# Issuing the first two loads of the memory matrices from inside the coefficient stage

## The diff under test

The loop body that issues a tile's eight loads becomes a function. It is called for tiles 0 and 1 ahead of the `endphase()` that closes the coefficient stage, where before it was called behind it. These two calls get waits of their own: the VectorE count after the last piece of `sigT` and its row sum (`sigT_v`), and the ScalarE count after the last reader of `qT` on that engine (`b0_e`). Tiles 2 to 7 are loaded as before. `memtok` is allocated a few lines later, in the same order as before.

```diff
--- before.py
+++ after.py
@@ -729,16 +729,13 @@
                     inc=sdbg, inc_k=16)
                 k.chend(sdbg)
         dbg_gate0 = sdbg.n
-        endphase()
 
         membuf = [ov.tensor(f"membuf{i}", [128, M4 * NCK * 256], BF16, 4, 4)
                   for i in range(2)]
-        memtok = ov.tensor("memtok", [128, 8 * D], BF16, 4, 5)
-
         mem_t = [a2_t, a2_t]
-        ev_v = 0
-        ev_s = 0
-        for et in range(8):
+        mld_et = {}
+
+        def emit_memload(et, extra=()):
             buf = et % 2
             for m in range(M4):
                 for dq in range(2):
@@ -750,11 +747,26 @@
                                  et * 256:(et + 1) * 256].rearrange(
                             "(c p) w -> p c w", p=128)),
                         waits=([(tmm, mem_t[buf]), (sdbg, dbg_gate0)]
-                               + k.ch(s_me[buf])
+                               + list(extra) + k.ch(s_me[buf])
                                if (m == 0 and dq == 0) else ()),
                         inc=s_me[buf], inc_k=16)
-            mld = s_me[buf].n
+            mld_et[et] = s_me[buf].n
             k.chend(s_me[buf])
+
+        b0_e = ch["e"][NCK - 1]
+        emit_memload(0, extra=[(vve, sigT_v), (sse, b0_e)])
+        emit_memload(1, extra=[(vve, sigT_v), (sse, b0_e)])
+        endphase()
+
+        memtok = ov.tensor("memtok", [128, 8 * D], BF16, 4, 5)
+
+        ev_v = 0
+        ev_s = 0
+        for et in range(8):
+            buf = et % 2
+            if et >= 2:
+                emit_memload(et)
+            mld = mld_et[et]
             for ss in range(8):
                 grp = 4 * (ss % 2)
                 wts0 = [(s_me[buf], mld), (vve, coef_v)]
```

## The program it belongs to

```python
def _retrieve(q, memories, memory_norms):
    sigma_q = elu_plus_one(q)
    a_mem = jnp.einsum('bsd,mde->mbse', sigma_q, memories)
    raw = jnp.einsum('bsd,md->mbs', sigma_q, memory_norms)
    per_mem = a_mem / jnp.clip(raw, EPS, None)[..., None]
    rel = raw.mean(axis=-1)
    w = jax.nn.softmax(rel, axis=0)
    return jnp.einsum('mbse,mb->bse', per_mem, w)
# q = x @ w_q.T; x is (4, 2048, 2048), memories (4, 2048, 2048)
local_out = _local_causal_attention(q, k, v)      # 16 heads
g = jax.nn.sigmoid(gate)
out = (g * mem_out + (1.0 - g) * local_out) @ w_o.T
# then: layernorm(x + out), two quantized linear layers with relu^2, layernorm
```

## Baseline

| what | value |
|---|---|
| time, median of 3 runs | 3278.3 us (3067.25 to 3352.78) |
| the profiled execution: its time | 3051.03 us |
| the profiled execution: span of the slowest core | 3049.5 us (eight cores: 3025.3 to 3049.5) |
| TensorE busy | 2268.3 us, 74% of the span |
| VectorE, ScalarE, GpSimd busy | 37%, 23%, 9% |
| chain that ended last, by engine | TensorE 65%, VectorE 15%, DMA 9% |
| memory product, line 765 | 4096 matmuls, first at 1462.7 us, last at 1911.3 us |
| loads of `membuf`, issue to landing | 5.8 / 14.0 / 40.4 us (min, median, max) |

### Profiler output for the unedited kernel

One profiled execution on the slowest core, in us unless ns is written; L12 is line 12 of the kernel. 1 busy time (PEld: TensorE's weight loads), 2 busy tenths in 40 slices (PEclk: granted clock), 3 DMA queues, 4 the chain that ended last, 5 costly groups with the idle time before them and its releaser, 6 DMA issues.

```text
span 3049.5 us, 37963 instructions; the slowest of 8 cores (3025.3 to 3049.5 us)
## 1 busy us (share of the span) xinstructions
PE 2268.3 (74%) x14858; PEld 1452.1 (48%) x14858; DVE 1137.7 (37%) x1393; ACT 711.6 (23%) x1232; POOL 287.7 (9%) x453
## 2 busy tenths in 40 slices
PE   0199799898988988960899999587347992445883
PEld 0044353452543534510788888233225881334773
DVE  0043313333233233244111111535336766655444
ACT  0021123323323223243011111022232222341221
POOL 4100130211211202001010100000000000000000
PEclk9999999999999999985899999589557995677987
DMA  7700151432433415214474570164102532103422
GB/s 104 118 1 1 38 94 56 111 97 69 93 87 97 83 60 118 72 42 51 65 108 56 73 95 1 21 125 110 49 0 84 159 119 83 56 1 94 128 84 111
DMA packets 194597, 229.58 MB, mean 75 GB/s; under 512 B 15091, under 2 KB 162548, under 8 KB 193396
## 3 DMA queue, kind: packets, MB, share of 16 engines
q0 software_dynamic: 134160, 109.10, 22.0%
q1 hardware_dynamic: 59108, 109.66, 11.4%
q10 hardware_dynamic: 1152, 8.39, 0.7%
HBM read 294.23 MB, written 8.39 MB: 99 GB/s over the span
## 4 chain that ended last, share of the span: by engine, by line
PE 65%; DVE 15%; DMA 9%; issue 3%; ACT 3%; POOL 2%; DVEq 2%; ACTq 0%; POOLq 0%; SPq 0%
PE ps_all L765 15%; PE ps_all L482 8%; PE ps_all L462 7%; PE ps_all L316 7%; PE ps_all L1116 7%; PE ps_all L1311 5%; PE ps_all L534 4%; PE ps_all L529 3%; PE ps_all L977 2%; PE ps_all L552 2%; DVE wdb L1274 2%; DMA wfd<-wdnT 2%; DMA xTb<-xT 2%; DMA wqb<-wqT 1%; PE ps_all L421 1%
## 5 line engine op out<-in xcount | busy, mean ns | idle before, releaser
L765 PE MATMUL ps_all<-membuf,sigT 128*128 128x256 bf16 x4096 | 448.8, 273 | 45.1 <-DMA membuf<-mem 45.1
L765 PEld LDWEIGHTS ps_all<-membuf,sigT 128*128 128x128 bf16 x4096 | 401.4, 98 | 92.4 <-issue 45.2
L316 PE MATMUL ps_all<-xTb,wqb 128*128 128x512 bf16 x1024 | 223.9, 382 | 139.4 <-DMA wqb<-wqT 139.4
L1311 PE MATMUL ps_all<-wdb,rtq 128*128 128x256 bf16 x2048 | 256.8, 294 | 92.2 <-DVE wdb L1274 53.9
L1311 PEld LDWEIGHTS ps_all<-wdb,rtq 128*128 128x128 bf16 x2048 | 213.9, 105 | 135.0 <-issue 95.8
L1116 PE MATMUL ps_all<-wub,xqT 128*128 128x256 bf16 x2048 | 253.4, 291 | 23.0 <-DVE wub L1057 9.6
L1116 PEld LDWEIGHTS ps_all<-wub,xqT 128*128 128x128 bf16 x2048 | 210.4, 103 | 64.7 <-issue 29.5
L482 PE MATMUL ps_all<-vw,xTb 128*128 128x256 bf16 x2048 | 229.9, 276 | 12.4 <-DVE lsT L430 12.4
L462 PE MATMUL ps_all<-xTb,kw 128*128 128x512 bf16 x1024 | 225.0, 382 | 15.2 <-DMA kw<-wkT 15.2
L316 PEld LDWEIGHTS ps_all<-xTb,wqb 128*128 128x128 bf16 x1024 | 100.7, 98 | 262.0 <-issue 143.0
L482 PEld LDWEIGHTS ps_all<-vw,xTb 128*128 128x128 bf16 x2048 | 202.4, 99 | 43.8 <-issue 18.0
(11 more groups left out here) (160 smaller groups left out, 2158.1 us busy)
## 6 DMA issues: line engine op xcount, KB each, us to landing
swst<-wupT SPq DMA_DIRECT2D x64, 512.0 KB, 4.5
swst<-wdnT SPq DMA_DIRECT2D x64, 512.0 KB, 4.4
membuf<-mem POOLq DMA_DIRECT2D x64, 512.0 KB, 14.0
wfs<-wupT POOLq DMA_DIRECT2D x16, 1024.0 KB, 6.4
wfs<-wupT SPq DMA_DIRECT2D x16, 1024.0 KB, 6.0
wfd<-wdnT SPq DMA_DIRECT2D x16, 1024.0 KB, 6.7
wfd<-wdnT POOLq DMA_DIRECT2D x16, 1024.0 KB, 6.6
xTb<-xT POOLq DMA_DIRECT2D x64, 128.0 KB, 8.2
```

The costliest lines, as they stand in the source:

```text
L316: k.emit("tensor", lambda t, oc=oc, lc=lc, dc=dc, bank=bank: t.matmul(ps[bank][:, 0:CH], wqb[:, dc * D + oc * 128: dc * D + (oc + 1) * 128 ...
L765: k.emit("tensor", lambda t, ss=ss, m=m, dc=dc, bank=bank, buf=buf: t.matmul(ps[bank][:, 0:256], sigT[:, dc * OWN + ss * 128: dc * OWN + ( ...
L1311: k.emit("tensor", lambda t, ss=ss, ic=ic, bank=bank, buf=buf: t.matmul(ps[bank][:, 0:256], rtq[:, qbase(ss) + ic * 128: qbase(ss) + ic * ...
```

## On the chip

About level: a run takes 0.39% less time than it did.

| | before | with the change |
|---|---|---|
| median of all runs | 3063.07 us (13 runs, 3054.53 to 3352.78) | 3054.54 us (13 runs, 3040.67 to 3274.15) |
| profiled execution: time | 3051.03 us | 3043.2 us |
| profiled execution: span of the slowest core | 3049.5 us | 3041.7 us |
| mean span of the eight cores | 3036.5 us | 3024.9 us |

The ratio of the changed kernel to the one before is 0.9961, with a 95% interval of 0.9945 to 0.9976. Two of the three runs known when the prediction was made, 3278.3 and 3352.78 us, lay 7% and 9% above the median of 13, and the ratio leaves out such runs, as it does those in which the record shows one die with a lower granted clock (0.81 for 0.88 in a run of the changed kernel at 3240.99 us).

The account below looks back on a forecast made before the run. The kernel was taken to wait for data here, TensorE idle 45.1 us on a membuf load. Issuing the loads earlier saves 13 us of 3049.5 (0.4%); from the 3278.3 us median that gives 3265 us, range 3030 to 3340 us.

Parts of the forecast that it names:

- The level: Whole kernel: 13 us off the median of 3278.3 us, predicted 3265 us; chance of within 2% 0.92.
- The loads issued 13.0 us earlier: End of sigT: GpSimd's first memory loads issue at about 1407.1 instead of 1420.1 us, half a microsecond after release.
- One for one from the issue to the product: Memory product: with transfers the same in size, order and queue, its first matmul comes 13.0 us earlier, 1449.7 instead of 1462.7.
- The small steps beside the loads: Coefficient steps, 13 us: run beside the loads, end 30 us before they land and so leave the path.
- the way to "slower": Loads slow the small VectorE and TensorE steps, which must grow from 13 to over 56 us; slower by over 2%: 0.03.
- Nothing gives it back: Memory product: all 45.1 us of TensorE's wait is this one, later tiles' loads never hold it up, clock stays so.

## Review

### Why the effect was forecast right and the time wrong

The main cause of the measured outcome is the issue time of the first memory tile's loads. They used to wait for the end of the coefficient steps, 58.3 us after the stage that computes `sigT` began, though nothing that they overwrite was read later than the pieces of `sigT`. The change issues them at 45.3 us, 13.0 us earlier. TensorE has nothing to do until they land, so the product starts 9.9 us earlier in the mean of the eight cores of one execution, their mean span is 11.6 us shorter (12.5 us over all executions that the ratio counts), and the time falls by 0.39% (ratio 0.9961, 0.9945 to 0.9976), 12 us. That it is the issue and not something else in the edit was shown by moving it further, with the buffers laid over other memory. With the loads issued in the middle of the `sigT` stage the ratio was 0.9871 and the product 29.5 us earlier. With them at the start of that stage it was 0.9837 and 39.3 us, and there TensorE's wait for the loads was gone. With the second tile's loads alone put back where they were, the ratio was 0.995: the first tile's place carries it.

Point by point:

- **The level: wrong, and this is the step that failed.** The prediction took 13 us off the median of 3278.3 us and gave 3265 us. Measured was 3054.54 us, against 3063.07 us for the kernel before in 13 runs. The first three runs lay at 3067, 3278 and 3353 us, and the profiled execution, which the whole sum was read from, took 3051.03 us. A base of 3051.03 or of the lowest run, 3067.25 us, would have given 3038 or 3054 us. The median of three such runs was not the kernel's level, and 3265 us read against the measured 3063.07 us of the kernel before would be 6.6% slower, not 0.4% faster. The range, 3030 to 3340 us, held the time only because it was 310 us wide, 26 times the effect.
- **The loads issued 13.0 us earlier: right.** It took 0.6 us from the last row sum of `sigT` to the issue, as the prediction had it.
- **One for one from the issue to the product: right in kind, with a varying term taken as fixed.** The sum carried one core's 42.6 us of load over unchanged. From issue to product it was 27 to 50 us by core before the change, since the two cores of a pair share what they read (197 GB/s landed for one alone, about 150 each together) and the second to start waits longer. Its mean was 39.0 us before and 42.1 us after, so the product moved 9.9 us and not 13. About 2 of these 3.1 us go with the pairs starting closer together (11.5 us apart in the mean before, 9.7 after; an estimate from the four pairs before), which the change was not shown to cause; the rest stays open. From a pair's first issue to its second core's product it was 57.6 us in the mean both before and after, and over all counted executions the mean span fell by 12.5 us, near the 13 forecast. That 12 us were measured for 13 is therefore no proof of the size to the microsecond.
- **The small steps beside the loads: right that they don't matter.** They were forecast to end 30 us before the loads land; they end 29.5 us before (57.9 and 87.4 us). They slowed by 0.3 us where the way to "slower" needed 43 us. With all the loads of both tiles issued at the start of the `sigT` stage they didn't slow at all (last coefficient at 57.6 us, as before).
- **Nothing gives it back: right.** The product takes 449.6 us after 448.8, its granted clock rises much as before (0.96 in its first 67 us for 0.98, 1.00 in the 70 us after them in both), and later tiles never hold it up.
- **What the prediction didn't see:** the second tile's loads share the transfer with the first's. In the 42.6 us from issue to product before the change 6.3 MB landed, though tile 0 is 4.2 MB as bf16 (8.4 MB as read). With the second tile's loads held back until the first tile had landed, on every core, the product came another 9.3 us earlier (78.1 for 87.4 us), with a ratio of 0.9936 (0.9899 to 0.9974), and the second tile still came in time.

### What to carry to other kernels

A load's place in the program is worth about what its issue moves by, up to the point where something else is last: here 13 us of a load of 42, and the whole wait once the buffer lay over memory that was free at the start of the `sigT` stage. Look for the last reader of what the buffer overwrites, not for the end of the stage; and don't start the load of the next tile before the one that an engine stands waiting for has landed. Take the base of a forecast from the run that the profile shows, and compare the other runs with it before using their median: here one of three agreed with it and two lay 7% and 10% above it.

### What the runs showed of the hardware that was not expected

- Two cores of a pair slow each other's loads: 197 GB/s landed alone against about 150 each (394 and 300 read). With 6 to 15 us between their issues, the same two-tile load kept the product waiting from its issue for 27 to 50 us, by core, before the change and 33 to 51 with it.
- Loads issued later in the same queue took bandwidth from those ahead of them: 6.3 MB landed before the 4.2 MB of the first tile were complete. With eight loads alone on every core the product started 26 to 37 us after their issue, with eight more behind them 33 to 51 us.
- Sixteen loads that convert f32 to bf16, issued by GpSimd beside ScalarE's and VectorE's sigma steps, slowed these by nothing that the trace shows: 57.6 us to the last coefficient with and without them. Nor did these steps slow the issuing: fifteen loads took GpSimd 13.15 us there, and 13.15 us with VectorE idle in the kernel before.
